# Unread matrix products in TensorE's waits, two weights fetched sooner, and the first attention stack in halves

**Profile.** How to read it: one execution, slowest core, us unless ns; L and a number is a source line. 1 busy time by engine, 2 the same in 40 slices (tenths; PEclk the granted TensorE clock), 3 DMA queues, 4 the chain that set the end, 5 groups by cost and what they waited for, 6 DMA issues and landing times. The chain is left out here.

```text
span 2406.4 us, 49951 instructions
## 1 busy us (share of the span) xinstructions
PE 2165.5 (90%) x19430; PEld 1753.4 (73%) x19430; DVE 1487.4 (62%) x3884; ACT 1027.2 (43%) x1986; POOL 679.8 (28%) x772
## 2 busy tenths in 40 slices
PE   7799999999999998798789975899999878987998
PEld 7688888888888887676689961445455447766998
DVE  2565664746566474588656645667777628875665
ACT  4343434334343443334345531555555544433554
POOL 3210110201011110356522224333333115752222
PEclk8899999999999999899989986899999989998999
DMA  7300000000000000412657756445454326113775
GB/s 239 119 19 11 10 10 10 19 2 19 10 11 10 10 2 18 117 53 71 237 163 223 224 146 137 87 80 85 81 86 82 55 74 215 45 45 124 226 223 140
DMA packets 155907, 212.85 MB, mean 88 GB/s; under 512 B 51656, under 2 KB 140000, under 8 KB 150368
## 3 DMA queue, kind: packets, MB, share of 16 engines
q1 hardware_dynamic: 140844, 190.33, 28.0%
q0 software_dynamic: 12864, 17.38, 4.4%
q10 hardware_dynamic: 1968, 1.97, 0.4%
HBM read 141.93 MB, written 67.69 MB: 87 GB/s over the span
## 5 line engine op out<-in xcount | busy, mean ns | idle before, releaser
L2413 DVE CUSTOM_DVE_ANT_0 bank<-bank,b_raw_masks 128x512 f32<-128x512 f32 (+3 forms) x512 | 239.7, 518 | 143.3 <-PE bank L2647 136.1
L2537 ACT ACTIVATE b_probsT<-bank 128x512 f32<-128x512 f32 x320 | 181.1, 603 | 176.2 <-PE bank L2647 144.6
L2134 PE MATMUL bank<-e_hT_hi,k_rwkv 128*128 128x256 f32 x1088 | 220.6, 287 | 2.8 <-DVE e_hT_lo L2038 2.8
L2134 PEld LDWEIGHTS bank<-e_hT_hi,k_rwkv 128*128 128x128 f32 x1088 | 179.0, 192 | 3.6 <-DVE e_hT_lo L2038 3.6
L2647 PE MATMUL bank<-b_k_stacked,b_q_stacked 96*128 96x512 bf16 (+3 forms) x512 | 130.8, 320 | 47.5 <-DVE b_neg_max L2413 21.8
L790 POOL TENSOR_TENSOR probs<-probs,rcp 128x512 f32<-128x512 f32 x64 | 66.8, 1044 | 345.9 <-DVE rcp L659 345.9
L2134 PE MATMUL bank<-e_hT_lo,k_rwkv 128*128 128x256 f32 x544 | 154.1, 283 | 0.0
L2148 PE MATMUL bank<-v_rwkv_hi,e_hidden_hi 128*128 (+1 forms) x544 | 152.7, 281 | 0.0
L2148 PE MATMUL bank<-v_rwkv_lo,e_hidden_hi 128*128 (+1 forms) x544 | 152.3, 280 | 0.0
L2148 PE MATMUL bank<-v_rwkv_hi,e_hidden_lo 128*128 (+1 forms) x544 | 152.2, 280 | 0.0
L2095 ACT ACTIVATE e_relu<-bank,k_bias 128x256 f32<-128x256 f32 x272 | 113.3, 469 | 77.1 <-PE bank L2134 74.0
(11 more groups left out here) (360 smaller groups left out, 6108.8 us busy)
## 6 DMA issues: line engine op xcount, KB each, us to landing
k_rwkv<-scratch_k SPq DMA_DIRECT2D x32, 2048.0 KB, 7.4
b_q_stacked<-scratch_b_parts SPq DMA_DIRECT2D x96, 128.0 KB, 4.4
scratch_b_parts<-b_part SPq DMA_DIRECT2D x93, 128.0 KB, 2.8
b_k_stacked<-scratch_b_parts SPq DMA_DIRECT2D x90, 128.0 KB, 4.4
rows<-scratch_rows SPq DMA_DIRECT2D x34, 258.0 KB, 7.7
scratch_rows<-rows SPq DMA_DIRECT2D x16, 516.0 KB, 8.0
x_tokens<-in_x_dram SPq DMA_DIRECT2D x8, 512.0 KB, 8.1
scratch_x_out<-x_tokens SPq DMA_DIRECT2D x8, 512.0 KB, 2.9
```

Of the source, the lines that this page charges most:

```text
L2134: last = nc.tensor.matmul(data[:, half * ROWS:(half + 1) * ROWS], ff.k_part(i % 2, a)[:, k, at:at + P], hT[b][:, i % 2, k], start=n == 0, ...
L2413: last = nc.vector.tensor_tensor_reduce(data[:, at:at + size], data[:, at:at + size], raw_masks[:, T - size:T], -1.0, LARGEST, ALU.add, AL ...
L2537: nc.scalar.activation(probsT[:, ring, u], fl.data("st", pair, u)[:], ACT.Exp, scale=DB ** -0.5).then_inc(fl.released("st", pair, u), 1)
```

**Old kernel.**

- time, median of 3 runs: 2402.73 us (2400.3 to 2404.08)
- profiled execution: 2408.2 us, span 2406.4 us
- mean granted clock of TensorE: 0.950
- TensorE busy: 2165.5 us, 90%
- VectorE busy: 1487.4 us, 62%
- ScalarE busy: 1027.2 us, 43%
- GpSimd busy: 679.8 us, 28%
- first router, from its first transposes: 963 to 1204 us
- causal attention, from its first loads: 1424 to 1966 us

**Task.**

```python
x = x + _L0_attn_a_ref(_layernorm(x), ...)   # landmark attention, 16 heads of 64
x = x + _L0_ffn_ref(_layernorm(x), ...)      # gate, router over 3 experts, experts
x = x + _L0_attn_b_ref(_layernorm(x), ...)   # causal attention, 16 heads of 16, rotary
x = x + _L0_ffn_ref(_layernorm(x), ...)      # the same layer with the same weights

# inside _L0_attn_b_ref
q = _apply_rotary(q, cos, sin)
k = _apply_rotary(k, cos, sin)
scores = jnp.einsum('bhqd,bhkd->bhqk', q, k) * scale
scores = jnp.where(causal[None, None], -jnp.inf, scores)
out = jnp.einsum('bhqk,bhkd->bhqd', softmax(scores), v)

# inside _L0_ffn_ref
att_out = sigmoid(xln @ Wr) * (xln @ Wv) @ Wo
rwkv_state = xln @ Ws
x = x + att_out
out_rwkv = square(relu(h @ K_rwkv)) @ V_rwkv            # experts 0 and 1
out_trans = (h @ W1) * sigmoid(rwkv_state @ W2) @ W3    # expert 2
```

**Change tried.**

`keep_awake` issues transposes of the identity into a PSUM bank that nothing reads at that time. They are placed at the start of both routers, ahead of the last W3 product of both routers, at the start of `layer_b` and ahead of its first scores, each group behind a wait on another engine's step. In the first router W1 and W3 (pieces 3 and 4) are issued before the clears instead of after. In `layer_b` the first stack is loaded in two parts, heads 0 to 3 and 4 to 7, and the first scores wait for the first part; the x loads of batches 3 to 7 are issued one after each batch's stacks instead of all at once; and the keys of the first batch's second half (step 3) are rotated and split by VectorE instead of GpSimd.

```diff
+def keep_awake(core, data, n):
+    for _ in range(n):
+        core.nc.tensor.transpose(data[:, 0:P], core.ident[:], core.ident[:])
...
+            if prepares:
+                load_raw(3)
+                load_raw(4)
             sp.wait_ge(s["empty_done"], 2)
             for i in range(CLEARS):
...
-                for n in range(3, 8):
+                for n in range(5, 8):
                     load_raw(n)
...
+            spare = banks.data[7]
+            keep_awake(core, spare, 8)
+            pe.wait_ge(s["mv_done"], TT)
+            keep_awake(core, spare, 9)
+            pe.wait_ge(s["norm_steps"], 3)
+            keep_awake(core, spare, 6)
+            pe.wait_ge(s["norm_steps"], 8)
+            keep_awake(core, spare, 4)
+            pe.wait_ge(s["xq_done"], 2)
+            keep_awake(core, spare, 3)
             pe.wait_ge(s["xq_done"], TT)
...
                     rank()
+                    spare = begin("w3", m, 0)
+                    keep_awake(core, spare, 10)
+                    pe.wait_ge(s["position_done"], m * 5 + 5)
+                    keep_awake(core, spare, 6)
+                    pe.wait_ge(s["t_hi"], m * CT + 1)
+                    keep_awake(core, spare, 5)
+                    pe.wait_ge(s["last_t_lo"], 1)
+                    keep_awake(core, spare, 4)
                     third()
...
-FIRST_KEYS = (0, 1)
+FIRST_KEYS = ((0, 1), (0, 3))
+FIRST_PAIRS = 2
+FIRST_HEADS, LATER_HEADS = slice(0, 2 * FIRST_PAIRS), slice(2 * FIRST_PAIRS, HEADS_H)
...
-                stack(sp, 0, 0, 0)
-                for n in range(FIRST_X, B):
-                    load_x(n)
+                stack(sp, 0, 0, 0, s["first_heads"], FIRST_HEADS)
+                stack(sp, 0, 0, 0, stack_loaded[0], LATER_HEADS)
+                sp.wait_ge(s["keys_stored"], 48)
+                stack(sp, 1, 0, 1, stack_loaded[0], LATER_HEADS)
                 for n in range(B):
                     for step in range(4):
                         if n or step >= 2:
                             spread(n, step)
+                    if n + FIRST_X < B:
+                        load_x(n + FIRST_X)
...
-                    if slot == FRONT["qk"][1] + 1:
-                        first_keys()
+                    for k in range(2):
+                        if slot == FIRST["qk"][2 * k + 1] + 1:
+                            first_keys(k)
...
-                        stack(act, 1, 0, 1, (3, 4, 5, 0, 1, 2))
+                        stack(act, 1, 0, 1, s["first_heads"], FIRST_HEADS, (3, 4, 5, 0, 1, 2))
...
+                def until_stacked():
+                    for wait, n in (((s["hi_done"], 2), 8), ((s["keys_split"], 1), 8), ((s["keys_stored"], 48), 32)):
+                        pe.wait_ge(*wait)
+                        keep_awake(core, spare, n)
+
+                spare = banks.data[5]
                 pe.wait_ge(core.ident_loaded, 16)
+                keep_awake(core, spare, 6)
+                pe.wait_ge(s["mv_done"], TT)
+                keep_awake(core, spare, 10)
+                pe.wait_ge(s["rstd_done"], 1)
+                keep_awake(core, spare, 4)
+                pe.wait_ge(s["xn_done"], 2)
+                keep_awake(core, spare, 3)
...
-                            if u == 0 and pair % PAIRS_H == 0:
+                            if u == 0 and pair == 0:
+                                until_stacked()
+                                pe.wait_ge(s["consts_done"], CONSTS)
+                                pe.wait_ge(s["first_heads"], STACK_DMAS * 16)
+                            if u == 0 and (pair == FIRST_PAIRS if pair < PAIRS_H else pair % PAIRS_H == 0):
                                 half = half_of(pair)
-                                pe.wait_ge(s["consts_done"], CONSTS)
                                 pe.wait_ge(stack_loaded[half % STACK_BUFS], STACK_DMAS * 16 * (half // STACK_BUFS + 1))
```

More of the change, by code:

```diff
@@ L2220, in layer_b @@
         parts_out, max_out = scratch("b_parts", (B * 4, 3, P, T)), scratch("b_max", (B * 2 + 1, MAX_PARTS * HEADS_H, T))
-        names = ("loaded", "late_loaded", "masks_loaded", "keys_stored", "consts_done", "ones_done", "rows_done", "rows_stored", "rows_loaded", "stats_done", "mv_done", "var_done", "rstd_done", "xn_done", "turn_done", "rot_done",
+        names = ("loaded", "late_loaded", "masks_loaded", "keys_stored", "first_heads", "consts_done", "ones_done", "rows_done", "rows_stored", "rows_loaded", "stats_done", "mv_done", "var_done", "rstd_done", "xn_done", "turn_done", "rot_done",
                  "hi_done", "rest_done", "mid_done", "lo_done", "parts_stored", "max_split", "max_stored", "first_stored", "keys_turned", "keys_rotated", "keys_rest", "keys_split", "rcp_done",
@@ L2233, in by_pool @@
         def by_pool(at):
-            return at + 1 - (at > FIRST_KEYS[1])
+            return at + 1 - sum(at > step for _, step in FIRST_KEYS)
         def batch_at(slot, offset):
@@ L2297, in layer_b, with stack @@
         last_unit = len(UNITS) - 1
-        def stack(eng, side, b, at, rows=range(len(Q_PARTS))):
+        def stack(eng, side, b, at, done, heads=slice(0, HEADS_H), rows=range(len(Q_PARTS))):
             for row in rows:
-                eng.dma_start(stacked[side][b][row * DB:(row + 1) * DB, :, :],
-                              parts_out[at, (Q_PARTS, K_PARTS_B)[side][row]].rearrange("(h d) t -> d h t", d=DB)).then_inc(stack_loaded[b], 16)
+                eng.dma_start(stacked[side][b][row * DB:(row + 1) * DB, heads, :],
+                              parts_out[at, (Q_PARTS, K_PARTS_B)[side][row]].rearrange("(h d) t -> d h t", d=DB)[:, heads, :]).then_inc(done, 16)
         with nc.Block() as block:
@@ L2316, in spread @@
                     b = half % STACK_BUFS
-                    sp.wait_ge(s["lo_done"], by_pool(at))
+                    sp.wait_ge(*((s["keys_split"], 2) if (n, step) in FIRST_KEYS else (s["lo_done"], by_pool(at))))
                     for c in range(3):
@@ L2322, in spread @@
                     sp.wait_ge(s["parts_stored"], (at - 1) * 48)
-                    stack(sp, side, b, at)
+                    stack(sp, side, b, at, stack_loaded[b])
                 sp.dma_start(raw_masks[:], dram["masks"]).then_inc(s["masks_loaded"], 16)
@@ L2386, in swap @@
                         ready((s["keys_split"], 1))
+                    elif at == 5:
+                        ready((s["keys_split"], 2))
                     elif at >= 2:
@@ L2391, in swap, with first_keys @@
                         fl.released("qk", n, step), 1)
-                def first_keys():
-                    v_ = nc.vector
-                    ready(read("qk", *FIRST_KEYS))
+                def first_keys(k):
+                    v_, at = nc.vector, 2 * k + 1
+                    ready(read("qk", 0, at))
                     v_.tensor_tensor(swapped[:, 1], swapped[:, 1], sin[:], ALU.mult).then_inc(s["keys_turned"], 1)
-                    ready((s["keys_turned"], 1))
+                    ready((s["keys_turned"], k + 1))
                     v_.tensor_tensor(rotated[:, 1], rotated[:, 1], swapped[:, 1], ALU.add).then_inc(s["keys_rotated"], 1)
-                    ready((s["hi_done"], 2))
+                    ready((s["hi_done"], at + 1))
                     v_.tensor_tensor(rotated[:, 1], rotated[:, 1], parts[0][:, 1], ALU.subtract).then_inc(s["keys_rest"], 1)
-                    ready((s["mid_done"], 2))
+                    ready((s["mid_done"], at + 1))
                     v_.tensor_tensor(parts[2][:, 1], rotated[:, 1], parts[1][:, 1], ALU.subtract).then_inc(s["keys_split"], 1)
@@ L2517, in _ @@
                     for n, step in inputs_at(slot - 1, "qk"):
-                        if (n, step) != FIRST_KEYS:
+                        if (n, step) not in FIRST_KEYS:
                             split_rest(n, step)
@@ L2541, in high @@
                     at = n * 4 + step
-                    act.wait_ge(*((s["keys_rotated"], 1) if (n, step) == FIRST_KEYS else (s["rot_done"], by_pool(at))))
+                    act.wait_ge(*((s["keys_rotated"], step // 2 + 1) if (n, step) in FIRST_KEYS else (s["rot_done"], by_pool(at))))
                     if at in (2, 3):
@@ L2550, in middle @@
                     at = n * 4 + step
-                    act.wait_ge(*((s["keys_rest"], 1) if (n, step) == FIRST_KEYS else (s["rest_done"], by_pool(at))))
+                    act.wait_ge(*((s["keys_rest"], step // 2 + 1) if (n, step) in FIRST_KEYS else (s["rest_done"], by_pool(at))))
                     nc.scalar.activation(parts[1][:, at % 2], rotated[:, at % 2], ACT.Copy).then_inc(s["mid_done"], 1)
-                    if (n, step) == FIRST_KEYS:
+                    if (n, step) == FIRST_KEYS[0]:
                         act.wait_ge(s["keys_split"], 1)
```

**Estimate beforehand.** It took TensorE's waits on short chains at four seams as the bound: 11 us first router, 3 second router, 5 both tails, 9 attention, 28 in all. 2402.7 less 28 gives 2375 us, 2364 to 2389 eight times in ten.

**Effect.** The edit saved 1.1% of the run time.

The changed kernel took 2378.43 us, the median of four runs (2377.76 to 2380.61), against 2403.4 us for the kernel before on the same chip (2400.3 to 2409.93). The ratio is 0.9894, with a 95% interval of 0.9873 to 0.9916: 25 us, or about 1%, faster. A later comparison of the same two kernels gave 0.9911 (0.989 to 0.9931). The profiled execution after has a span of 2375.7 us, and a second profile of the same code one of 2375.4 us. The profile before was taken in an execution of 2408.2 us, 5 us above the median, so its span is 30.7 us longer where the times differ by 25.

A forecast was written before the change was run, and what follows sets the result against it.

The forecast's parts named there:

- First router: Router start: W1 issued ahead of the clears arrives before it is wanted, projection 8 to 9 us earlier; about 11 us together.
- The part forecast for the clock: First router's start: unread products in the waits hold the clock, granted at 0.50 before; another 2 to 3 us.
- Second router: Its start, no weight change: unread products make twelve products and the transposes before them run faster; about 3 us.
- Router tails: End of both routers: last W3 product and the expert stage behind it leave the low clock; about 2.5 us each.
- Attention's start: Middle attention: x loads later and half a stack awaited bring first scores from 1469.45 to near 1460; about 9 us.
- VectorE's second key chain: Attention's start: VectorE's work on the second half's keys should be over about when the first scores start, near 1460.
- The way to end slower: Unread products overrun their events, VectorE's keys delay first maxima several us, delayed clears cancel W1's gain; about 2410 us, slower 0.02.

**Why the prediction was right.**

The forecast was 2375 us, within 2364 to 2389; the kernel took 2378.4 (ratio 0.9894, interval 0.9873 to 0.9916). It added 28 us of gains where 25 came. The main cause is the one it named: at two places TensorE stood still for transfers that bulk on the DMA queues held up, those waits went away or shrank, and everything behind moved forward. Fetching W1 and W3 ahead of the clears is worth about 11 us (with that alone undone the kernel took 2389.7 us), the attention's new load order about 10 us (with that undone, and the keys given back to GpSimd, 2388.9 us), and the unread products, all of them, about 7 us (without them 2387.6 us). These add to a little more than the whole, and each has an uncertainty of 2 or 3 us. By the profiles the first router and the attention, for which 20 us were forecast, gave about 22, and the second router and the two router tails about 3 of the 8 forecast.

**First router, forecast 11 us: right.** The forecast was that W1, issued before the clears, would be there before it is wanted. The wait of 8.06 us is gone, since W1 is issued sooner and lands 2.8 us after its issue instead of 10.1. The clears are issued as fast as before (10.41 us against 10.29), and the projection behind the product on W1 starts 24.4 us after the stage's layer norm instead of 37.1; in a second profile 27.1. Without any unread products it starts after 27.3 us, so the order alone gave about 10 us. The part forecast for the clock, 2 to 3 us, is the part that varies: it was there in one profile and missing in the other.

**Second router, forecast 3 us: too much.** The same waiting products, without a new weight order, were to save twelve products at half speed. In one profile of the changed kernel the projection came 18.1 us after the layer norm, in another 15.9, before 18.6: a gain of 0.5 or 2.7 us. Over eight profiles with these products it came four times after 18.1 and four times after 15.9 us, so that the forecast was met in half of the executions; this term was sized as if the products always held the clock. In the first profile the first projection's products ran at 1.2 GHz all the same, as its stretch from 1948 to 1952 us shows.

```profile
1948.00:1952.00 4.00, 4.00 (x10) 3.13 (x11) 0.00 (x0) 1.21 (x1) 0.78 (x2) 0.52 0.19 39
```

Columns: length, busy us of PE, PEld, VectorE, ScalarE and GpSimd, granted clock, DMA share, GB/s.

**Router tails, forecast 2.5 us each: about 1 each.** The last W3 product does run at full clock in the two profiles of the changed kernel, and the first router ends 1.6 us sooner after its last rank product. The step that failed is that the experts behind it would keep that clock. They begin with a load of rows that TensorE waits 2.82 us for and with a split on VectorE, 1.41 us; the clock falls in these, and 5.6 us of expert products run at 0.50. The first expert product also comes 0.7 us later after the router's end than before, so 0.9 us stays at the first tail. That this was the lost part is shown by filling those waits: in a kernel with unread products there, the expert stages are 2 to 3 us shorter each. That kernel, which also has more of them in the routers' first tokens and at the attention's start, and takes the next batch's statistics behind the first two maxima, takes 2370.8 us.

**Attention's start, forecast 9 us: right in size, partly by other steps.** The forecast had the x loads in the way of the key stack. They are: with a whole stack the first scores come 38.4 us after the layer norm beside the x loads and 32.0 us without; splitting the stack gives another 1.6 us. The scores gained a little more than was forecast, 10.2 us, and the first maximum less, 8.3 us. VectorE's second key chain was over about when the forecast had it, 1.0 us behind the scores' start; what the forecast left out is the next batch's statistics. Before, VectorE took them while it waited for the scores; now the key chain fills that time and they stand ahead of the first maximum, with 1.6 us. That VectorE would then set the pace holds: 7.3 us are left where the first scores are turned. The stage as a whole ended 12.4 us sooner. The 5 us that come on top, behind the first turned scores, cannot be credited to the change: five profiles with exactly this attention took 453.6, 453.9, 455.5, 457.0 and 459.5 us for that part, and the kernel before 458.8. Over those five the stage took 528.2 us in the mean, 10.3 less than before.

**VectorE instead of GpSimd for the second half's keys: no effect on the time.** The forecast gave it no gain, and named a delay of the first maxima by several us as a danger. The chain held the first one up by 0.4 us (its last step ends 1.0 us behind the scores' start, and before the change the maximum followed after 0.6), and the statistics behind the chain by another 1.5. With GpSimd again the kernel took 2378.5 us, against 2378.0 in the same comparison. The first turned scores come after 70.2 us then, against 72.4 and 71.7 with VectorE.

**The way to end slower did not happen.** The unread products overrun the events that they wait beside by 0.5 us at most (at the attention's start, whose transposes begin 5.1 us after the layer norm instead of 4.6), the clears lose 0.1 us of issue, and the first maximum comes sooner and not later. A larger overrun can happen: in a kernel extended by more of them, 18 such products ahead of the second expert stage met the low clock, took 3.60 us, and put the first expert product at 8.3 us behind the router's end instead of 5.8.

A rival reading was that the unread products made most of the gain through the clock, since its mean rose from 0.950 to 0.963. It falls with the kernel without them: still 2387.6 us, 16 us ahead of before. Over all executions the median clock was 0.953 before, 0.956 without the products and 0.964 with them, so they bring about three quarters of the clock's rise and only 7 of the 25 us; the likely reason, not tested, is that many of them fill waits that last as long as before. The clock is not out of the other 16 us either. With W1 behind the clears again, the projection behind the wait starts at the low clock (0.77 us for its first product instead of 0.50), so a wait that goes away takes a slow stretch with it; how much of the 16 us that is was not measured. What stays open is how the 7 us of the products divide: without those at the router fronts 2381.8 us, without those at the tails 2383.6 us, both within the spread of the changed kernel.

**What to carry to other kernels.**

Look at the issue order of the queue before the bandwidth: a small load that the next stage waits for belongs ahead of the bulk that nobody waits for, and the bulk loses next to nothing by it (8.06 us of wait for 0.1 us of issue here). The gain is not in the issue alone: behind the bulk the small loads took 10 us to land, ahead of it 3. Where a start waits for a whole set of loads, await the part that the first products use or move the other loads behind it; either one brought the first scores forward by most of the gain here. In the kernel's time the two were not equal: 2381.5 us with the other loads moved alone, 2386.4 us with the stack in halves alone, about 2378 us with both, though these intervals overlap in part. Unread products that hold the clock paid only as far as the work behind them had no further wait, so fill the chain of waits to its end or not at all, and put them right behind real work rather than after an idle stretch. Price the change by undoing each part alone, since the mean clock can rise by much more than the time falls.

**What the runs showed of the hardware.**

Identical code did not get its clock in the same places in two executions. At the first router's start, the kernel after in its second profile (timeline of TensorE):

```profile
962.01 1.92 PE L1833 MATMUL bank<-ident,f_xq 128*128 128x128 f32 x8
963.72 3.41 PE L1839 MATMUL bank<-norms,raw 128*128 128x1 f32 x16
```

The eight transposes took 1.92 us here and 1.09 us in the first profile, and the sixteen norm products 3.41 against 1.84, with the same unread products ahead of them: low clock (1.2 GHz) in one, high (2.4 GHz) in the other. The first projection began with 7 products at a spacing of 0.41 us or more in the first profile and with 11 in the second, ahead of others at 0.23. The Trainium skill, page "TensorE: Matmul & The Clock Gate", section "What's actually happening", says of a kernel's start that the number of matmuls at the low clock varies between runs of the same kernel. These two profiles show the same in the middle of one. Over eight profiles with the same products at this place, the first projection came 12.6 us after the layer norm twice, 13.5 three times and 15.0 three times, and without the products after 15.0 to 15.2 us. The size of it was not expected: single stages of the same code differ by 2 to 6 us between profiles (the attention behind its first turned scores from 453.6 to 459.5 us over five), as much as the smaller parts of this change were to bring, so a gain of 3 us in one stage cannot be read from one profile of each kernel.

The key stack's transfers, issued from ScalarE, took longer beside x loads that SyncE issued: 13.9 us from the stack's first issue to the scores with them, 8.5 us without. The Trainium skill, page "DMA: Bandwidth & Descriptors", section "Issuing engines are not separate DMA queues", says that transfers from different issuing engines share the same 16 DMA engines and interleave; the two runs fit that.
